# A decoder layer on one core: both long parts written out for all 64 pairs instead of looped

### Which function is being tuned?

```python
x = layernorm(x + self_attention(x))                 # causal, 16 heads of 8 channels
x = layernorm(x + cross_attention(ctx, x, mask))     # 16 heads of 64 channels, queries from x,
                                                     # keys and values from [ctx, x]
x = layernorm(x + experts(x))                        # 8 heads; each takes the top expert of 2048 by
                                                     # product keys, gathers its low-rank rows and
                                                     # adds them into a shared 128-256-128 FFN (gelu)
```

### What was edited?

`steps` no longer makes a loop. It calls the body with a plain Python number for every step from -10 to 73, and steps that have no real pair give no instructions. All 64 pairs of both parts are thus straight code on all five engines; every count in a wait and every address is a constant; waits on zero or less vanish; the `nop` of `wait_apart` is gone. The order of calls in each body, the operations, the tiles and the buffers stay as they were.

```diff
+EDGE = 10
 class Pair:
-    def __init__(self, base, off):
-        self.base, self.off = base, off
-        self.t = 2 * base + off
-        self.slot = off % 2
-        self.turn = base + off // 2
+    def __init__(self, t):
+        self.t, self.slot, self.turn = t, t % 2, t // 2
 
     def at(self, d):
-        return Pair(self.base, self.off + d)
+        return Pair(self.t + d)
 
     def real(self):
-        return not isinstance(self.t, int) or 0 <= self.t < PAIRS
+        return 0 <= self.t < PAIRS
 
 def wait(eng, sem, value):
-    if isinstance(value, int) and value <= 0:
-        return
-    eng.wait_ge(sem, value)
-
-
-def wait_apart(eng, sem, value):
-    if isinstance(value, int):
-        return wait(eng, sem, value)
-    eng.wait_ge(sem, value)
-    eng.nop(nofuse=True)
-
-
-def steps(eng, body, first, last, ahead, behind):
-    peeled = behind + 3
-    for s in range(first, peeled):
-        body(Pair(0, s))
-    turns = (PAIRS - ahead - peeled) // 2
-    with eng.Fori(0, turns) as i:
-        body(Pair(i, peeled))
-        body(Pair(i, peeled + 1))
-    for s in range(2 * turns + peeled, last + 1):
-        body(Pair(0, s))
+    if value > 0:
+        eng.wait_ge(sem, value)
+
+
+def steps(body):
+    for s in range(-EDGE, PAIRS + EDGE):
+        body(Pair(s))
...
-            steps(pe, step, -3, PAIRS + 6, **LOOP)
+            steps(step)
...
             def key_tops(n, c):
                 if not n.real():
                     return
-                wait_apart(dve, sims_done, 4 * n.t + c + 1)
-                wait_apart(dve, gate_sum_done, n.t)
+                wait(dve, sims_done, 4 * n.t + c + 1)
+                wait(dve, gate_sum_done, n.t)
```

More of the change, by code:

```diff
@@ L372, in self_attention @@
         projected_ps = bank[:, 7, 2 * P:2 * P + DIM]
-        LOOP = {"ahead": 2, "behind": 1}
         block = stack.enter_context(nc.Block())
@@ L388, in step @@
                     sp.dma_start(x_row[n.slot][:, :], x[bass.ds(n.t * P, P), :]).then_inc(row_loaded[n.slot], 16)
-            steps(sp, step, 0, PAIRS + 1, **LOOP)
+            steps(step)
         @block.tensor
@@ L478, in step @@
                 values(s)
-            steps(pe, step, -3, PAIRS + 3, **LOOP)
+            steps(step)
         @block.scalar
@@ L522, in step @@
                 turn_copy(s.at(1))
-            steps(act, step, -3, PAIRS + 3, **LOOP)
+            steps(step)
         @block.gpsimd
@@ L537, in step @@
                 scale(s)
-            steps(pool, step, -3, PAIRS + 3, **LOOP)
+            steps(step)
         @block.vector
@@ L597, in aggregate @@
                     return
-                wait_apart(dve, stats_done, n.t + 1)
+                wait(dve, stats_done, n.t + 1)
                 nc.vector.bn_aggr(mv[:, :], stats[:, :]).then_inc(mv_done, 1)
@@ L630, in step @@
                 norm(s.at(-1))
-            steps(dve, step, -3, PAIRS + 3, **LOOP)
+            steps(step)
             dve.wait_ge(normed, PAIRS)
@@ L647, in cross_attention_and_experts @@
     EXP = FH + 1
-    LOOP = {"ahead": 2, "behind": 7}
     with ExitStack() as stack:
@@ L814, in step @@
                     sp.dma_start(out[bass.ds(n.t * P, P), :], result[n.slot][:, :]).then_inc(stored[n.slot], 16)
-            steps(sp, step, -3, PAIRS + 6, **LOOP)
+            steps(step)
             for p in range(2):
@@ L850, in scores @@
                 b, half = u % 2, u // 2
-                wait_apart(pe, q_copied, 4 * n.t + 2 * half + 2)
-                wait_apart(pe, exp_done, 4 * (4 * n.t + u - 1))
+                wait(pe, q_copied, 4 * n.t + 2 * half + 2)
+                wait(pe, exp_done, 4 * (4 * n.t + u - 1))
                 ps = scores_ps[u % 2].rearrange("p (i k) -> p i k", i=4)
@@ L956, in kv_norm @@
                     return
-                wait_apart(act, kv_shift_done, n.t + 1)
-                wait_apart(act, kv_gained, n.t)
+                wait(act, kv_shift_done, n.t + 1)
+                wait(act, kv_gained, n.t)
                 for half in range(2):
@@ L969, in out_norm @@
                     return
-                wait_apart(act, o_shift_done, n.t + 1)
+                wait(act, o_shift_done, n.t + 1)
                 nc.scalar.activation(X[:, n.t, :], o_resid[:, :], ACT.Identity, bias=o_shift[:, 0:1],
@@ L984, in stage_x_lin @@
                     return
-                wait_apart(act, gelu_done, n.t)
+                wait(act, gelu_done, n.t)
                 nc.scalar.activation(x_lin, X[:, n.t, :], ACT.Copy).then_inc(x_lin_done, 1)
@@ L990, in stage_x @@
                     return
-                wait_apart(act, x_normed, n.t + 1)
-                wait_apart(act, x_t_copied, n.t)
+                wait(act, x_normed, n.t + 1)
+                wait(act, x_t_copied, n.t)
                 nc.scalar.activation(x_now[:, :], X[:, n.t, :], ACT.Copy).then_inc(x_staged, 1)
@@ L1086, in step @@
                 exps(s.at(2), 0)
-            steps(act, step, -3, PAIRS + 6, **LOOP)
+            steps(step)
         @block.gpsimd
@@ L1141, in bias_x @@
                     return
-                wait_apart(pool, o_resid_done, n.t)
+                wait(pool, o_resid_done, n.t)
                 nc.gpsimd.tensor_tensor(x_bias[:, :], X[:, n.t, :], gb[:, BO, :], ALU.add).then_inc(x_biased, 1)
@@ L1158, in gather @@
                 if heads[0] == 0:
-                    wait_apart(pool, index_done, n.t + 1)
-                wait_apart(pool, resid_step, (EXP + 1) * (n.t - 2) + heads[-1] + 2)
+                    wait(pool, index_done, n.t + 1)
+                wait(pool, resid_step, (EXP + 1) * (n.t - 2) + heads[-1] + 2)
                 for h in heads:
@@ L1194, in step @@
                 kv_scales(s.at(1))
-            steps(pool, step, -3, PAIRS + 6, **LOOP)
+            steps(step)
         @block.vector
@@ L1224, in kv_moments_end @@
                     return
-                wait_apart(dve, kv_stats_done, 2 * n.t + 2)
-                wait_apart(dve, kv_rstd_done, n.t)
-                wait_apart(dve, kv_hat_done, 4 * n.t)
+                wait(dve, kv_stats_done, 2 * n.t + 2)
+                wait(dve, kv_rstd_done, n.t)
+                wait(dve, kv_hat_done, 4 * n.t)
                 for k in range(2):
@@ L1240, in out_gain @@
                     return
-                wait_apart(dve, o_stats_done, 2 * n.t + 1)
-                wait_apart(dve, o_resid_done, n.t)
+                wait(dve, o_stats_done, 2 * n.t + 1)
+                wait(dve, o_resid_done, n.t)
                 nc.vector.bn_aggr(o_mv[:, 0, :], o_stats[:, 0, :]).then_inc(o_mv_done, 1)
@@ L1266, in out_aggregate_2 @@
                     return
-                wait_apart(dve, o_stats_done, 2 * n.t + 2)
+                wait(dve, o_stats_done, 2 * n.t + 2)
                 nc.vector.bn_aggr(o_mv[:, 1, :], o_stats[:, 1, :]).then_inc(o_mv_done, 1)
@@ L1318, in key_places @@
                     return
-                wait_apart(dve, tops_y_done, 8 * n.t + 4 * (c - 1))
-                wait_apart(dve, index_done, n.t)
+                wait(dve, tops_y_done, 8 * n.t + 4 * (c - 1))
+                wait(dve, index_done, n.t)
                 for h in range(4):
@@ L1460, in result_aggregate @@
                     return
-                wait_apart(dve, e_stats_done, n.t + 1)
-                wait_apart(dve, result_done, n.t)
+                wait(dve, e_stats_done, n.t + 1)
+                wait(dve, result_done, n.t)
                 nc.vector.bn_aggr(e_mv[:, :], e_stats[:, :]).then_inc(e_mv_done, 1)
@@ L1529, in step @@
                 louts(s.at(-4), (2, 3))
-            steps(dve, step, -3, PAIRS + 6, **LOOP)
+            steps(step)
 def kernel(**inputs):
```

### What did one profiled run look like?

The page is one execution under the profiler, slowest core; times in us unless marked ns, Lnnn a source line. Parts: engine busy times, 40 slices in busy tenths (PEclk is TensorE's granted clock), DMA queues, the critical chain, the costliest instruction groups (busy, mean ns, idle before and its releaser), DMA issues.

```text
span 1976.1 us, 58657 instructions
## 1 busy us (share of the span) xinstructions
PE 1783.3 (90%) x14762; PEld 1324.7 (67%) x14762; DVE 1757.4 (89%) x7783; ACT 1389.6 (70%) x4166; POOL 1244.9 (63%) x2011
## 2 busy tenths in 40 slices
PE   4888888689999999999999999999999999999962
PEld 3666666567777777777777777767777777777731
DVE  5999999825999999999999999999999999999997
ACT  3555555467788878787777777787777778788742
POOL 3111111135788777777777777777777777777763
PEclk8999999989999999999999999999999999999975
DMA  4111111100011000101001111011000101000000
GB/s 109 38 36 36 36 36 37 28 5 15 20 28 26 22 21 21 31 25 28 19 26 30 28 26 26 24 29 27 22 24 22 31 24 26 25 24 24 22 21 17
DMA packets 111868, 55.19 MB, mean 28 GB/s; under 512 B 72177, under 2 KB 103281, under 8 KB 111685
## 3 DMA queue, kind: packets, MB, share of 16 engines
q0 software_dynamic: 40960, 27.78, 5.7%
q1 hardware_dynamic: 70726, 25.73, 5.0%
HBM read 222.83 MB, written 4.19 MB: 115 GB/s over the span
## 4 chain that ended last, share of the span: by engine, by line
PE 49%; DVE 15%; issue 9%; ACT 5%; DVEq 1%; POOL 1%; DMA 0%; ACTq 0%; SPq 0%; POOLq 0%
PE bank L859 9%; PE bank L843 8%; PE bank L895 8%; PE bank L877 8%; PE bank L886 7%; PE bank L869 4%; DVE prod L1414 3%; DVE key_y L1323 2%; DVE best_y L1314 2%; ACT xprobs L1021 2%; DVE prod L1384 2%; PE bank L854 2%; PE bank L826 1%; PE bank L921 1%; DVE ntop L1204 1%
## 5 line engine op out<-in xcount | busy, mean ns | idle before, releaser
L1163 POOL DMA_INDIRECT rows<-in_table,index x512 | 532.4, 1040 | 169.8 <-issue 157.5
L1021 ACT ACTIVATE xprobs<-bank,ntop 128x128 f32<-128x128 f32 x1024 | 359.2, 364 | 36.2 <-DVE ntop L1204 36.1
L1150 POOL TENSOR_TENSOR xprobs<-xprobs,xinv 128x512 f32<-128x512 f32 x256 | 266.4, 1040 | 109.2 <-DVE xinv L1212 103.1
L843 PEld LDWEIGHTS bank<-kv_t,fold_a 128*128 128x128 f32 x2048 | 260.6, 193 | 78.5 <-issue 40.3
L895 PE MATMUL bank<-fold_g,ex_t 128*128 128x512 f32 x512 | 274.0, 617 | 42.8 <-DVE key_y L1323 29.7
L859 PE MATMUL bank<-kv_t,xq_t 128*128 128x128 f32 x2048 | 297.4, 288 | 0.0
L843 PE MATMUL bank<-kv_t,fold_a 128*128 128x128 f32 x2048 | 278.3, 279 | 2.0 <-ACT xq_t L1011 1.6
L859 PEld LDWEIGHTS bank<-kv_t,xq_t 128*128 128x128 f32 x2048 | 248.6, 191 | 30.8 <-issue 0.2
L877 PE MATMUL bank<-xprobs_t,kv 128*128 128x512 f32 x512 | 263.6, 597 | 0.0
L1403 DVE SCALAR_TENSOR_TENSOR bank<-rows,lin_g,bank 128x256 f32<-128x256 f32 x512 | 246.0, 480 | 0.5
L886 PE MATMUL bank<-fold_b,z_t 128*128 128x128 f32 x2048 | 239.2, 275 | 0.0
(11 more groups left out here) (165 smaller groups left out, 3762.9 us busy)
## 6 DMA issues: line engine op xcount, KB each, us to landing
x_t<-in_xT SPq DMA_DIRECT2D x128, 64.0 KB, 2.0
rows<-in_table,index POOLq DMA_INDIRECT x512
x_row<-in_x SPq DMA_DIRECT2D x64, 64.0 KB, 1.8
c_row<-in_ctx SPq DMA_DIRECT2D x128, 32.0 KB, 2.1
result<-result SPq DMA_DIRECT2D x64, 64.0 KB, 1.5
factors<-in_wq_t SPq DMA_DIRECT2D x1, 512.0 KB, 5.0
factors<-in_wk_t SPq DMA_DIRECT2D x1, 512.0 KB, 6.3
factors<-in_wv_t SPq DMA_DIRECT2D x1, 512.0 KB, 7.4
```

The source lines that it names most:

```text
L843: last = nc.tensor.matmul(q_ps[:, h * P:(h + 1) * P], fold_a[:, 4 * c + h, :], x_tokens, start=True, stop=True)
L1021: nc.scalar.activation(probs[u % 2][:, i, :], scores_ps[u % 2][:, i * P:(i + 1) * P], ACT.Exp, bias=ntop[u % 2][:, i:i + 1], accum_out=tot ...
L1150: nc.gpsimd.tensor_tensor(probs[u % 2][:, :, :], probs[u % 2][:, :, :], inv[u % 2][:, :].rearrange("p (i k) -> p i k", k=1).broadcast_to([ ...
L1163: nc.gpsimd.indirect_dma_start(out=rows[n.slot][:, h, :], out_offset=None, in_=table, in_offset=bass.IndirectOffsetOnAxis(ap=index[n.slot] ...
```

### How fast was the old version?

| | before |
|---|---|
| median of 3 runs | 1980.14 us (1977.01 to 1980.85) |
| the profiled execution | 1977.86 us |
| its span, first to last instruction | 1976.1 us |
| PE (matmul) busy | 1783.3 us, 90% |
| DVE busy | 1757.4 us, 89% |
| ACT busy | 1389.6 us, 70% |
| POOL busy | 1244.9 us, 63% |
| mean granted TensorE clock | 0.974 |
| instructions counted | 58657 |
| instruction DMA queues | 159 packets, 1.30 MB and 23 packets, 0.38 MB |

### Faster or slower?

Faster: a run takes 2.5% less time than it did.

The changed kernel takes 1928.5 us (median of 4 runs, 1926.8 to 1930.57) against 1978.58 us (median of 4 runs, 1975.89 to 1980.85). The ratio is 0.9748, with a 95% interval from 0.973 to 0.9766. The profiled execution took 1927.55 us.

What follows compares the result with a forecast made beforehand. The prediction took PE to set the second part's pace, with the loop making it wait through DVE. From 1980 us it took 42 us (second part) and 17 us (self attention), giving 1921; it predicted 1922 us, range 1905 to 1945.

Steps and rivals of the forecast that it cites:

- PE would then be full: Second part: PE is busy 93.00 of 93 us over straight steps, so the change can't give more there.
- 42 us on the second part: Second part: making 52 looped steps straight saves 0.80 us each (23.60 against 22.80), 42 us.
- 17 us on self attention: Self attention: 58 looped steps save 0.29 us each, 17 us; called the weaker term, with bounds 8 and 20 us.
- DVE's stop, and PE waiting behind it: Second part, turn start: DVE stands 1.87 us with no semaphore outstanding; the loop makes PE, the busiest engine, wait.
- The floor of 5.14 us a step: Self attention: two straight steps near the start take 10.29 us, 5.15 each, against 5.43 looped.
- The prediction's rival: 110 formerly looped steps: code loading stops PE 1.9 us each, 209 us lost, 2130 us; slower by over 0.2%: chance 0.05.
- its mild form: Straight code: a milder loading delay, some tens of us, would only use up part of the gain; no separate chance.

### Why was the prediction right, and where it was off?

The prediction was 1922 us, with a range of 1905 to 1945; the measured time is 1928.5 us. It said that steps in straight code were to be had in the kernel before already, that these show what every step would take, and that PE would then be full. It put 42 us on the second part and 17 us on self attention, whose sum gives 1921 us.

**The main cause.** In the second part DVE, at each of the 25 jumps back to the head of its loop, stood still for 1.7 us on average (42.2 us in all, 2.0 at most) with no wait outstanding. DVE was busy 93% of the turn (44.15 of 47.40 us), too much to catch up at once, and PE waited 1.1 us on average for the similarities in PSUM that DVE was late to read. PE was the engine without slack, so each jump made the part 1.6 us longer (40.0 us over 25 jumps): the 1.1 us, 0.3 us more for another result of DVE 8 us behind that wait, and smaller pieces. With DVE alone written out the kernel took 1934.63 us against 1979.85, which is 45 of the 50 us that the whole change brought; with everything written out but DVE, 1975.57 us. The prediction named DVE's stop, and PE waiting behind it, as the path, and that held.

**The size in the second part.** 42 us were forecast and 39.0 came. Straight steps took 22.80 us as read. The 23.60 us of a looped step came from 22 of the 52; all of them have a mean of 23.57, which makes 52 x 0.77 = 40.0 us. Another 1.0 us went in one irregular pair of steps (23.39 and 23.16 us), whose cause is not shown; the pair is there with PE alone left in its loop too (23.36 and 23.16 us).

**The size in self attention.** This is the term that was mis-sized: 17 us were forecast, 0.29 for each of 58 steps, and 12.2 us came, inside the bounds of 8 to 20 that it had. The floor of 5.14 us a step was right, and most steps reach it. But one step in three is longer, up to 6.10 us, 4.6 us in all. With PE alone left in its loop this irregularity is gone but for one or two steps, and in its place each turn costs 0.15 us: that kernel takes 1928.59 us, the same time. So the straight code of PE costs about what its loop cost. The instruction queue shows the difference, from 100 to 200 us in the change and then with PE looped (packets, MB, share):

```profile
q8 instruction: 13, 0.21, 0.9%
q14 instruction: 5, 0.04, 0.1%
```

```profile
q14 instruction: 5, 0.04, 0.1%
```

PE's code comes in by 13 packets in 100 us when it is straight, and by none when it is looped. How a packet delays a step was seen once, in the longest one. SyncE's issues of the x loads, and then the matmul that needs them:

```profile
84.08 0.88 SPq L359 DMA_DIRECT2D x_t<-in_xT  x2
...
94.36 2.23 SPq L359 DMA_DIRECT2D x_t<-in_xT  x2
```

```profile
98.35 0.68 PE L419 MATMUL bank<-x_t,w_self 128*128 128x128 f32 x4 [0.36 <-DMA x_t<-in_xT]
```

The pair of issues took 2.23 us instead of 0.88, and PE waited for the load. The second of the two ran from 94.77 to 96.59 us, and one packet of PE's code starts in that stretch:

```profile
q8 instruction: 1, 0.02, 4.8%
```

It is a pattern: 33 of the 128 issues of x took over 0.7 us in the change, each of them overlapping a packet of this queue in time, against 3 of 128 with PE alone left in its loop. That every long step comes about this way is not shown.

**What the steps of self attention lost before.** The 0.29 us of a looped step have two sources. With DVE looped every step takes 5.32 us, in short and in long turns alike, and with DVE straight 5.14. These 0.18 us are not jumps, as their number makes no difference, nor the nops, with which the step still takes 5.14 us. What DVE does with registers is left, its waits on counts held in them among it; it was not measured alone. The rest is turn starts of the other engines, mostly PE's. In the second part the same register work costs nothing that can be seen, as DVE has the room and PE sets the pace.

**The way to the other side.** The prediction's rival was that long straight code would outrun its loading, at worst by 1.9 us a step, for 2130 us. It did not: between 700 and 1500 us PE is busy in 800.00 of 800 us. It was there at most in its mild form, the 4.6 us in self attention.

**Why a turn start stops DVE.** The stop comes where DVE's code has to be brought in again. In the kernel before no instruction packet moved between 100 and 200 us, so the loops of self attention ran from what was at hand, and no stop of over 0.15 us stands at DVE's jumps there. From 1000 to 1200 us, in the second part, there were these:

```profile
q14 instruction: 21, 0.17, 0.3%
```

That is 5 packets of 8 KB in each of 4.2 turns, and with DVE alone written out the same 200 us have 10. So DVE's looped code was fetched again on every turn, at twice the rate of straight code, while the loops of PE, ACT and POOL, which DVE's straight code ran beside, left no such bursts.

One of the packets belongs to the jump. At all 25 jumps of the second part a packet of queue 14 starts 1.87 to 2.08 us ahead of the turn's first DVE operation, which is between 0.4 us ahead of the stop's beginning and 0.1 us behind it. These are the instruction packets of three windows: 1139.2 to 1139.4 us of the kernel before, whose stop lasts from 1139.31 to 1141.18 us; 1222 to 1224 us of a kernel with all engines looped but in two long turns per part (26 steps each in this one), whose stop of 1.56 us ends at 1223.99; and 1093.5 to 1094.0 us of a kernel with DVE alone looped, four steps per turn, whose stop of 2.65 us ends at 1096.54.

```profile
q14 instruction: 1, 0.01, 9.6%
...
q14 instruction: 1, 0.01, 1.0%
...
q14 instruction: 2, 0.02, 14.9%
```

With 26 steps per turn it is one packet again, 1.90 us ahead, and the stop is as short as with two steps. With four steps per turn two packets or more start within the 3.2 us ahead of each of the 12 turns, and the stop is 2.2 to 3.3 us; why there are two is not known. With DVE alone looped, 28 steps per turn in self attention, a packet starts 1.94 us ahead of DVE's restart, 0.74 us into the stop of 2.68 us. PE's two stops in the kernel with two long turns have a packet of 16 KB on queue 8, 2.97 and 3.04 us ahead of PE's restart; in turns of two steps PE's loops fetched next to nothing (23 packets on that queue in the whole run, against 122 with straight code) and did not stop.

The Trainium skill, in "Runtime: NRT & Kernel Launch", section "Instruction fetch mechanics", says that prefetch is purely sequential, and: "A taken branch whose target isn't in the current 2-page window forces a DMA fetch of the target page before execution can continue". The trace agrees: a packet at every jump that stopped DVE, and none between 100 and 200 us, where no jump did. The packet itself took only 0.3 to 0.5 us at the 25 jumps; what fills the other 1.4 to 1.6 us up to the first operation stays unshown.

### What carries over to other kernels?

When a kernel has peeled steps beside a loop, time them against each other before anything is built: the difference times the looped steps gave 59 us here, and 50 came. Look first for an engine whose long loop body ends in an "issue" gap at the first line of the body, and write that engine out alone: DVE alone brought 45 of the 50 us, with PE's and the other loops kept. Turns that are a little longer need not help: DVE with four steps per turn, half the jumps, took 1980.03 us, as much as before, since each stop was longer and the granted TensorE clock fell behind 8 of the 12. Very long ones do: two turns per part on all engines took 1947.73 us, 32 of the 50 us.

### What did the runs show of the hardware?

- A jump back stopped DVE for less than 0.15 us over a short body that was not fetched again, and for 1.5 to 3.3 us over longer ones, with an instruction packet 1.9 to 3.2 us ahead of the restart each time. The stop did not grow steadily with the body: 1.7 us on average for two steps of the second part, 2.5 us for four, 1.56 us for 26. PE, which had no stop in turns of two steps, stood 3.5 us after 28 steps of self attention.
- A stop on another engine can cost twice. When PE waited 2.1 us for DVE, the granted clock had a mean of 0.93 over the 24.4 us from DVE's restart on, and that step took 24.0 instead of 22.8 us. This followed 8 of 12 waits of 1.7 to 2.7 us; behind 25 waits of 0.9 to 1.4 us the clock stayed at 1.00.
- DVE's loop form cost 0.18 us over a step of 5.14 us in self attention, with jumps and nops ruled out, and nothing visible in the second part, where PE sets the pace.
